# Shift rows on ScalarE's queue, late loads behind the first bands' parts, and new order tables in an eight-core attention kernel

**Trace summary.** How to read it: one execution, slowest core, us unless ns; L and a number is a source line. 1 busy time by engine, 2 the same in 40 slices (tenths; PEclk the granted TensorE clock), 3 DMA queues, 4 the chain that set the end, 5 groups by cost and what they waited for, 6 DMA issues and landing times. The chain is left out here.

```text
span 129.1 us, 2697 instructions; the slowest of 8 cores (125.1 to 129.1 us)
## 1 busy us (share of the span) xinstructions
PE 112.0 (87%) x956; PEld 81.2 (63%) x956; DVE 81.9 (63%) x200; ACT 68.0 (53%) x144; POOL 46.0 (36%) x100
## 2 busy tenths in 40 slices
PE   5998996992199999979999999879999999999830
PEld 2596993660194667757676655457767997995400
DVE  0599925060422748999997869963225998799232
ACT  1844626497015389470318588958638313621960
POOL 8910000011000000609999930662045964356000
PEclk9999996897555699999999999999999999999995
DMA  2989999998765689764004000000000000000012
GB/s 82 238 209 303 234 149 167 215 189 161 183 165 135 157 288 160 59 93 41 3 5 131 14 2 5 0 0 8 3 0 0 5 0 0 0 0 0 0 43 86
DMA packets 12005, 11.40 MB, mean 88 GB/s; under 512 B 6264, under 2 KB 11000, under 8 KB 11752
## 3 DMA queue, kind: packets, MB, share of 16 engines
q1 hardware_dynamic: 10840, 9.93, 38.5%
q10 hardware_dynamic: 1152, 1.30, 4.3%
HBM read 6.65 MB, written 0.40 MB: 55 GB/s over the span
## 5 line engine op out<-in xcount | busy, mean ns | idle before, releaser
L486 POOL TENSOR_TENSOR Pn<-Ex,rg 121x392 f32<-121x392 f32 (+1 forms) x14 | 7.6, 578 | 33.2 <-DVE rg L1168 33.2
L948 ACT ACTIVATE P<-banks 126x480 f32<-126x480 f32 (+5 forms) x32 | 13.8, 453 | 8.7 <-PE banks L770 7.9
L1212 DVE SCALAR_TENSOR_TENSOR AC<-banks,XQ,AC 128x336 f32<-128x336 f32 (+5 forms) x32 | 16.9, 602 | 0.0
L876 ACT ACTIVATE pk<-banks,XQ 128x232 bf16<-128x232 f32 (+3 forms) x24 | 11.6, 539 | 9.5 <-PE banks L632 3.6
L809 PE MATMUL banks<-D,WT 128*128 128x224 f32 (+1 forms) x96 | 16.2, 328 | 0.0
L809 PEld LDWEIGHTS banks<-D,WT 128*128 128x128 f32 x96 | 15.9, 189 | 0.3 <-issue 0.3
L1125 DVE TENSOR_REDUCE wn<-banks 128x4 f32<-128x784 f32 (+2 forms) x16 | 13.5, 878 | 0.4 <-PE banks L752 0.4
L770 PE MATMUL banks<-Q,K 128*128 128x120 bf16 (+5 forms) x128 | 10.4, 204 | 0.4 <-ACT P L948 0.4
L783 PE MATMUL banks<-P,Vw 126*17 126x120 f32 (+5 forms) x256 | 10.6, 243 | 0.2 <-ACT OB L953 0.2
L1029 DVE SCALAR_TENSOR_TENSOR FP<-XQ,FP 128x256 f32<-128x256 f32 (+5 forms) x32 | 10.0, 388 | 0.0
L975 ACT ACTIVATE mb<-banks 128x448 f32<-128x448 f32 (+1 forms) x8 | 4.0, 498 | 11.3 <-PE banks L809 11.3
(11 more groups left out here) (196 smaller groups left out, 227.6 us busy)
## 6 DMA issues: line engine op xcount, KB each, us to landing
K<-pk SPq DMA_DIRECT2D x16, 122.5 KB, 3.4
XT<-in_dwr SPq DMA_DIRECT2D x1, 1152.0 KB
Q<-pk SPq DMA_DIRECT2D x16, 58.0 KB, 3.7
XT<-in_xt SPq DMA_DIRECT2D x1, 896.0 KB, 7.2
K<-in_cmask SPq DMA_DIRECT2D x3, 245.0 KB, 11.8
XT<-in_xt SPq DMA_DIRECT2D x1, 672.0 KB, 9.1
W<-in_wts SPq DMA_DIRECT2D x1, 672.0 KB, 15.3
K<-pk SPq DMA_DIRECT2D x6, 96.2 KB
```

What stands on the lines that cost most here:

```text
L486: g.tensor_tensor(dst, src, by, ALU.mult).then_inc(sem("c_norm"), 1)
L876: ins = a(pk[t][:, part, lo:lo + m], bank(BANK[name, t], C, m), ACT.Identity, bias=v(bias))
L948: a(P[n % 4][0:keys, 0:m], bank(BANK["scores", n], keys, m), ACT.Exp, scale=SCALE).then_inc(sem("w_exp"), 1)
L1212: ve.scalar_tensor_tensor(out=dst, in0=src, scalar=v(V_DW + 9 * grp + t), in1=dst, op0=ALU.mult, op1=ALU.add).then_inc(sem(f"side_taps{grp ...
```

**Timings so far.**

| what | value |
| --- | --- |
| time, median of 3 runs (lowest to highest) | 131.09 us (130.33 to 135.06) |
| profiled execution: its own time, span of its slowest core | 130.91 us, 129.1 us |
| busy in that span: PE, DVE, ACT, POOL | 112.0, 81.9, 68.0, 46.0 us |
| spans of the eight cores | 125.1 to 129.1 us |

**Task.**

```python
x = x + depthwise3x3(x, pos_w) + pos_b                  # feat, 56x56 pixels, 128 channels
blk = mean of feat over 8x8 blocks                      # 49 block rows
idx = top_k(lin(gelu(lin(blk, s1))), s2), 4)
y_cmp = _mha(Q, blk, blk, w[0]);  y_sel = _mha(Q, blk[idx], blk[idx], w[1])
q, k, v = _lin(feat, wq[2]), _lin(patches7x7(feat), wk[2]), _lin(patches7x7(feat), wv[2])
y_win = _lin(softmax(q . k * scale) . v, pj_w[2])
g = softmax(_lin(_ln(feat), g_w))
ym = g0 * y_cmp + g1 * y_sel + g2 * y_win + feat
t = depthwise3x3(_lin(ym, pin_w));  x1, x2 = split(t)
out = _ln(ym + _lin(gelu(x1) * x2, pout_w))
```

**Change tried.** Four things change. The shift rows are issued from ScalarE's queue and no more from SyncE's, with the same two transfers a band. In SyncE's table the masks of band 1 stand behind `parts0`, those of bands 2 and 3 and the late weights (pin and pout) behind `parts10`, and `taps0` behind them. In VectorE's table `centre0`, which reads the late weights, stands behind `maxima9`. The tables of all engines and the PSUM banks are new: `maxima0` to `maxima5` come between the logits and the folds, `scores0` comes ahead of the `values` jobs, and `fill2` is gone. The pooling is the same.

```diff
 PE_ORDER = table("""
-    fill2 conv0 gate_w0 conv1 conv2 conv3 conv4 key0 query0 pool0 rest0 pool1 rest1 pool2 pool3 key1 query1 key2 block0 query2 rest2 rank0 conv5 bias0
-    index0 rest3 query3 logits0 chosen0 logits1 keys0 logits2 rest4 fold_b0 fold_q0 rest5 fold_v0 key3 cscores0 rest6 fold_t0 values0 values1 cscores1
-    rest7 values2 maxima0 values3 maxima1 weights0 maxima2 maxima3 maxima4 mixed0 maxima5 turn0 maxima6 weights1 maxima7 maxima8 maxima9 mixed1 turn1
-    maxima10 scores0 maxima11 scores1 attend0 scores2 maxima12 scores3 attend1 scores4 attend2 scores5 attend3 turn2 scores6 maxima13 maxima14 scores7
-    attend4 scores8 maxima15 attend5 scores9 attend6 scores10 attend7 scores11 turn3 cscores2 scores12 attend8 scores13 attend9 cscores3 attend10 scores14
-    attend11 scores15 attend12 attend13 scores16 attend14 scores17 attend15 scores18 scores19 attend16 attend17 scores20 attend18 scores21 attend19
-    project0 scores22 attend20 scores23 attend21 scores24 attend22 scores25 attend23 scores26 project1 attend24 scores27 attend25 scores28 attend26
-    weights2 attend27 scores29 attend28 scores30 project2 attend29 mixed2 attend30 scores31 weights3 attend31 hidden0 hidden1 mixed3 project3 products0
-    products1 products2 products3 hidden2 hidden3 products4 products5 products6 products7 norm0 variance0 norm1 variance1""")
+    conv0 gate_w0 conv1 conv2 conv3 conv4 query0 key0 pool0 rest0 pool1 pool2 pool3 query1 query2 rest1 key1 block0 key2 rest2 rank0 conv5 bias0 index0
+    rest3 logits0 chosen0 maxima0 logits1 logits2 rest4 keys0 maxima1 query3 fold_b0 rest5 fold_v0 maxima2 fold_q0 maxima3 fold_t0 maxima4 key3 maxima5
+    turn0 rest6 cscores0 rest7 cscores1 scores0 values0 values1 values2 values3 attend0 scores1 maxima6 scores2 maxima7 scores3 attend1 scores4 attend2
+    scores5 attend3 scores6 weights0 maxima8 attend4 scores7 turn1 attend5 maxima9 attend6 weights1 maxima10 mixed0 maxima11 scores8 attend7 scores9
+    mixed1 turn2 scores10 maxima12 maxima13 scores11 attend8 scores12 attend9 project0 attend10 scores13 attend11 scores14 attend12 scores15 maxima14
+    maxima15 scores16 attend13 scores17 attend14 scores18 attend15 scores19 turn3 cscores2 cscores3 attend16 scores20 attend17 scores21 attend18 scores22
+    attend19 scores23 attend20 attend21 scores24 attend22 scores25 attend23 project1 attend24 scores26 attend25 scores27 scores28 attend26 scores29
+    attend27 scores30 attend28 scores31 attend29 weights2 attend30 weights3 attend31 project2 mixed2 project3 mixed3 hidden0 hidden1 products0 products1
+    hidden2 hidden3 products2 products3 products4 products5 products6 products7 norm0 norm1 variance0 variance1""")
 ACT_ORDER = table("""
-    start0 identities0 diag0 diag1 diag2 gate_w0 feature_rows0 band0 split0 split1 parts1 split2 band1 band2 split3 score_hidden0 table0 split4
-    feature_rows1 band3 split5 split6 squares0 squares1 split7 squares2 fold_q0 split8 fold_v0 gate_std0 split9 gate_exp0 split10 fold_t0 value_rows0
-    cexp0 value_rows1 split11 value_rows2 cexp1 value_rows3 weights0 weights1 exp0 exp1 exp2 exp3 exp4 exp5 exp6 exp7 exp8 exp9 exp10 out0 exp11
-    reciprocal0 exp12 exp13 cexp2 exp14 exp15 cexp3 exp16 exp17 out1 exp18 exp19 exp20 exp21 reciprocal1 exp22 exp23 exp24 exp25 out2 exp26 reciprocal2
-    exp27 exp28 weights2 exp29 exp30 exp31 weights3 out3 reciprocal3 middle0 table1 middle1 products0 products1 products2 products3 middle2 gelu0 gelu1
-    middle3 products4 products5 products6 products7 square0 gelu2 gelu3 table2 deviation0 square1 deviation1""")
+    start0 diag0 identities0 diag1 diag2 gate_w0 feature_rows0 band0 split0 split1 parts1 band1 band2 split2 split3 score_hidden0 table0 split4
+    feature_rows1 band3 split5 squares0 split6 squares1 split7 squares2 gate_std0 split8 fold_v0 fold_q0 fold_t0 split9 shift0 split10 gate_exp0 split11
+    exp0 cexp0 value_rows0 value_rows1 cexp1 value_rows2 value_rows3 exp1 exp2 exp3 exp4 exp5 exp6 weights0 exp7 shift1 weights1 exp8 out0 exp9
+    reciprocal0 exp10 shift2 exp11 exp12 exp13 exp14 exp15 exp16 exp17 exp18 out1 shift3 exp19 reciprocal1 exp20 exp21 cexp2 exp22 exp23 cexp3 exp24 exp25
+    out2 exp26 exp27 exp28 exp29 exp30 reciprocal2 exp31 weights2 out3 weights3 reciprocal3 table1 middle0 middle1 products0 products1 middle2 middle3
+    products2 gelu0 gelu1 products3 products4 products5 products6 gelu2 gelu3 products7 table2 square0 square1 deviation0 deviation1""")
 DVE_ORDER = table("""
-    conv0 conv1 means0 block0 rank0 centre0 bias0 index0 chosen0 logits0 keys0 logits1 fold_b0 logits2 gate_shift0 cshift0 gate_norm0 cgate0 cshift1
-    maxima0 maxima1 cgate1 maxima2 maxima3 maxima4 turn0 maxima5 maxima6 mixed0 maxima7 maxima8 maxima9 turn1 mixed1 maxima10 maxima11 maxima12 turn2
-    maxima13 maxima14 maxima15 turn3 spread0 cshift2 cshift3 cgate2 cgate3 shares0 spread1 project0 shares1 spread2 project1 shares2 project2 mixed2
-    spread3 shares3 mixed3 project3 taps0 gated0 gated1 taps1 gated2 gated3 normalized0 normalized1""")
+    conv0 conv1 means0 block0 rank0 bias0 index0 chosen0 logits0 maxima0 logits1 keys0 maxima1 logits2 fold_b0 maxima2 maxima3 maxima4 turn0 maxima5
+    gate_shift0 gate_norm0 cshift0 cshift1 cgate0 cgate1 maxima6 maxima7 maxima8 turn1 maxima9 centre0 maxima10 mixed0 maxima11 spread0 mixed1 turn2
+    shares0 maxima12 maxima13 maxima14 maxima15 project0 turn3 spread1 cshift2 cshift3 shares1 cgate2 cgate3 project1 spread2 shares2 spread3 project2
+    shares3 mixed2 project3 mixed3 taps0 taps1 gated0 gated1 gated2 gated3 normalized0 normalized1""")
 POOL_ORDER = table("""
-    setup0 features0 normalized0 normalized1 taps0 taps1 taps2 taps3 taps4 taps5 taps6 taps7 normalized2 normalized3 window0 window1 window2 rows0 window3
+    setup0 features0 normalized0 normalized1 taps0 taps1 taps2 taps3 taps4 window0 taps5 taps6 taps7 normalized2 normalized3 window1 window2 rows0 window3
     rows1 second0 second1 second2 second3 second4 second5 second6 second7""")
 SP_ORDER = table("""
-    ident0 image0 image1 weights0 masks0 row0 masks1 masks2 masks3 late_weights0 parts0 parts2 parts3 parts4 parts5 parts6 parts7 taps0 parts8 parts9
-    gate_out0 parts10 parts11 shift0 shift1 gate_in0 shift2 shift3 store0 store1""")
+    ident0 image0 image1 weights0 masks0 row0 parts0 masks1 parts2 parts3 parts4 parts5 parts6 parts7 parts8 parts9 parts10 gate_out0 masks2 masks3
+    late_weights0 taps0 parts11 gate_in0 store0 store1""")
 BANKED = [job for job in PE_ORDER if job[0] not in ("rest", "attend", "fill") and not (job[0] == "conv" and job[1] % 3) and not (job[0] == "pool" and job[1])]
 BANK = dict(zip(BANKED, map(int, (
-    "7447507510230430757475051474042502042704240247204254054574024505457054745454545754545754045705757404"
-    "0404075757454"))))
+    "7447501230750454045304350725072502470174250454520572027154714205474540245452075454547454545054747475"
+    "0501274744570"))))
 
 WNAMES = ("wq2", "wk2", "wv2", "s1", "wk0", "wv0", "wk1", "wv1", "wq0", "wq1", "pj0", "pj1")
 WCOL, NW = {}, 0
@@ -417,13 +417,6 @@
                 if kind == "taps":
                     sp.wait_ge(sem("blk_ready"), 1)
                     sp.dma_start(XT[:, 0:9 * HID], bc(dwr, [128, 9 * HID])).then_inc(sem("taps_loaded"), 16)
-                if kind == "shift":
-                    sp.wait_ge(*read_out("turn", n))
-                    m = QROWS * BANDS[n][1]
-                    half = PAIRS * QP[n]
-                    for e in range(2):
-                        dst = Q[n][SHIFT0:128, half * e:half * (e + 1)].rearrange("p (r n) -> p r n", r=PAIRS * QTILES)
-                        sp.dma_start(dst, nT[n % 2][:, MQ * e:MQ * e + m]).then_inc(sem(f"w_shift{n}"), 16)
                 if kind == "gate_out":
                     sp.wait_ge(sem("gates"), 1)
                     sp.dma_start(gate_rows.rearrange("(s p) -> p s", s=CT), G[:, :, 2], allow_slow_non_contiguous=True).then_inc(sem("gate_stored"), 16)
@@ -884,6 +877,13 @@
                             part_to_query(act, t, k)
                         if kp == part:
                             part_to_key(act, t, k)
+                if kind == "shift":
+                    act.wait_ge(*read_out("turn", n))
+                    m = QROWS * BANDS[n][1]
+                    half = PAIRS * QP[n]
+                    for e in range(2):
+                        dst = Q[n][SHIFT0:128, half * e:half * (e + 1)].rearrange("p (r n) -> p r n", r=PAIRS * QTILES)
+                        act.dma_start(dst, nT[n % 2][:, MQ * e:MQ * e + m]).then_inc(sem(f"w_shift{n}"), 16)
                 if kind == "value_rows":
                     act.wait_ge(sem("v_ones"), n + 1)
                     act.wait_ge(sem("values_done"), n + 1)
```

**Outcome.** Change in run time: +4.5%.

The kernel after takes 136.81 us (136.5 to 138.45, 4 runs) against 131.67 us for the kernel before (130.33 to 135.06, 4 runs): a ratio of 1.045, with a 95% interval of 1.031 to 1.059. It is slower. The ratio is not that of the two medians (1.039), since it goes by the executions without the slower state, in which the cores of one die show a lower granted clock and take longer, while a median takes in all executions. The profiled execution took 138.45 us, the span of its slowest core 136.7 us. The eight cores spanned 132.4 to 136.7 us.

A forecast was written before the change was run, and what follows sets the result against it. Ahead of the first maxima it took waits, not work, as the bound, and from 53 us a nearly always busy TensorE. 131.1 - 9.5 + 3 = 124.6 us; it predicted 124.5 us, range 121 to 129.5 us.

The forecast's parts named there:

- The late masks and weights: Bands 2 and 3: late masks hold `maxima8`, late weights in `centre0` can hold `maxima10` and `mixed0`; 1 us lost.
- The wait for the late weights in the front: Ahead of the logits: TensorE's 4.90 us wait goes, and full clock saves 3.1 and 1.5 us; 9.5 us won.
- What the front gives should arrive at the end.: From 53 us on TensorE is nearly always busy, so the front's 9.5 us should shorten the whole time.
- The shift rows on ScalarE's queue: Between the exponentials: 1.6 us an issue, about 3.2 us a band of ScalarE's queue; 2 us lost over four bands.
- The strongest way to the other side: Front clock stays low, four shift issues stall exponentials 3.2 us each; ends at 132 us; slower by over 2%: 0.07.

**Why the prediction was wrong.**

The main cause of the slower time is the store of the gate column, 847 writes of 4 bytes to device memory, and that the change issues the masks of bands 2 and 3, the late weights and the taps right behind it. On the slowest core the DMA engines moved 18 GB/s from 52 to 60 us, masks landed 16 to 20 us after their issue, and TensorE stood idle for 11.9 us ahead of band 2's first maxima. With the store written as 121 rows of 84 bytes and every order as in the change, the kernel took 128.7 us (0.975 of the kernel before) and not 136.8 us (1.045 of it).

Point by point:

- The late masks and weights, priced at 1 us together. This step failed, and it turned the sign. The prediction counted them as merely late and has no term for the gate's store, which stands directly ahead of them in SyncE's table. The wait measured 11.9 us on the slowest core and 11.7 to 14.4 us on the eight. The work behind it ran at a low clock: 4.77 us at 0.50 and 7.59 us at 0.84, from 60 to 80 us, which at full clock would take about 3.6 us less (4.77 x 0.50 + 7.59 x 0.16, an estimate). That is 15.5 us, while the span of this core grew by 9.0 us (127.7 to 136.7, one execution each), so some 6.5 us were won elsewhere on it, by this estimate (among them what a clock of 0.66 from 60 to 70 us had cost this core before). The late weights held VectorE's queue for 2.0 us more. With the store moved behind these loads, the masks landed in 3.6 to 6.2 us and the late weights in 6.4 us. Still the late issue isn't quite free: with the store as 121 rows TensorE waited 4.0 us ahead of band 2's first maxima on one core, 2.8 us on another and under 2 us on the rest.
- The wait for the late weights in the front. The prediction said that the column means of the late weights (`centre0`) hold VectorE's queue, that TensorE's 4.90 us of idle time and the low clock behind it go, and that this is worth 9.5 us. That was right in kind and too large in size. With the change the clock is 1.00 from 26 to 45 us on all eight cores, where it was 0.50 and 0.56 from 32 to 45 us on core 4. But the 9.5 us were read from core 4 alone, the core that waited longest: the others waited 0 to 3.4 us there. With the column means alone moved in the kernel before, the first shift rows were issued 1.2 to 6.9 us earlier, core by core, and the best that this move gave in time was 5.2 us.
- "What the front gives should arrive at the end." This step failed too. The same single move left the time at 132.0 us against 131.4 us, because the shift rows then fell into the 4-byte store's time: on three cores the scores waited 6.4 to 7.3 us for them. The prediction took the stretch from 53 us for one bound by TensorE's work; it was so only while nothing urgent was in flight behind the store. Without the 4-byte store the same move gave 126.4 us against 131.7 us.
- The shift rows on ScalarE's queue, taken at 1.6 us an issue and 3.2 us a band, 2 us lost in all. The cost was read wrongly from merged rows: the 6.68 us of four issues also holds the wait between two bands, and there are eight issues and not seven. One issue took 0.62 us at the median, and the two issues of a band 1.3 to 1.7 us. On the slowest core TensorE waited for shift rows for 2.0 us in the kernel after; that this is the 2 us of the forecast is luck, as it is one wait for a landing and not four stalls by issues. What the move to that queue costs or brings by itself was not tried.
- The strongest way to the other side was named as a low clock in front and shift issues that stall the exponentials. The slow side came, but by another way.

Even without the 4-byte writes the change won only 2.5%, half of the 5% that were forecast (124.5 against 131.1 us), while the column means alone, with the same wide store, took the time 5.1% below that of the kernel before. These two were measured on different chips, so it isn't shown, but it points to the new tables, the late loads and ScalarE's shift rows costing more together than they bring.

The store's own place had a sign ahead of the run. In the kernel before it was issued at 50.6 us on core 4, and right behind it the DMA engines were 1.23 busy (the share can come out above 1) and moved 65 GB/s, against 0.85 and 269 GB/s in the 5 us ahead. The question to ask there was what the change puts behind it. The two windows of the kernel before, with TensorE's clock, the DMA share and GB/s as the last three figures:

```profile
45.00:50.00 5.00, 4.90 (x30) 3.54 (x29) 2.91 (x9) 4.41 (x13) 0.00 (x0) 1.00 0.85 269
50.00:55.00 5.00, 4.97 (x39) 3.65 (x39) 4.38 (x13) 3.12 (x9) 2.05 (x4) 1.00 1.23 65
```

The Trainium skill, DMA: Bandwidth & Descriptors, section "Rules for kernel authors", says that a strided last dimension lowers to one descriptor per element. The trace agrees: with the store as 121 rows a core has 726 packets fewer than with 847 single elements (11279 and 12005), and 726 is 847 - 121. The same page of the Trainium skill, section "Why small descriptors are slow (HBM only)", says that transfers between on-chip buffers don't suffer the penalty of small descriptors. The shift rows are such a transfer, and small writes of another transfer delayed them all the same: in the kernel with the store behind all these loads, they were issued at 56.1 us on ScalarE's queue, three microseconds behind the store on SyncE's, and were waited for until 66.0 us. So being on-chip doesn't protect a transfer from the small writes of another one.

Open: whether the number, the size or the stride of the writes counts; whether the eight cores, which all store at that time, slow one another; and why moving the store to the last place also made the load that reads it back slow (14.5 us in place of 3.7 us). None of these was tried. The traces of that kernel hint at one answer to the last two. The cores that issued this load first, at 63.7, 67.7 and 70.5 us, had it landed after 14.5, 14.5 and 10.6 us, those that issued it at 72.2 to 76.6 us after 5.3 to 7.6 us, so that all landed between 78 and 83 us. It looks as if a load drags on until the last core's store is done, but that is not shown.

**What to carry to other kernels.**

Look for the scattered small stores before you reorder loads: in a table of DMA issues they are small (3.3 KB here), but here the landing of one was waited for 13 to 19 us, and transfers of both queues were held up in that time. A front that gets faster moves other transfers into such a stretch, so a gain there is only worth something once you have checked what is in flight when the freed work arrives. If a reordering brings nothing, try it again with the suspected transfer made cheap; here that told no clear gain from one of 5.2 us. And read a gain from all cores: the wait that the forecast counted with 4.9 us was 0 to 3.4 us on the seven others.

**What the runs showed of the hardware.**

- A store of 847 single floats to device memory was waited for 13.4 to 19.2 us behind its issue, over the eight cores of one kernel, and ended 16.5 us after the start of its issue in another (64.63 - 48.13), while 9.9 KB in 121 rows let the loads behind it run at 209 GB/s.
- The delay crosses queues: shift rows issued on ScalarE's queue at 56.1 us, behind a store issued on SyncE's at 53.2 us, were waited for until 66.0 us. In that kernel the engines were 0.09 busy from 60 to 70 us, and the load issued at 67.7 us took 14.5 us, so a low busy share doesn't mean that a transfer issued then is quick.
- The profile booked the largest wait of the kernel, 11.92 us, as "issue". The transfer behind it was found by the code's waits and the landing times: on core 0 the mask rows landed at 66.4 us and TensorE went on at 66.42 us.
